# Cross-attention scores from two float16 parts in the two row halves of TensorE

### Which function is being tuned?

```python
# cross-attention; x is normalized first, and the result is added to the residual
q = (x @ Wq + bq).reshape(B, N, 16, 16)
k = (y @ Wk + bk).reshape(B, M, 16, 16)
v = (y @ Wv + bv).reshape(B, M, 16, 16)
scores = einsum('bnhd,bmhd->bhnm', q, k) * scale
attn = softmax(scores, axis=-1)
out = einsum('bhnm,bmhd->bnhd', attn, v).reshape(B, N, 256)
h = relu(out @ W1 + b1)
return h @ W2 + b2
```

### Which lines change?

q and k are scaled by powers of two (a scale from the largest key in each row, taken on VectorE) and split into two float16 parts; four products of parts fill 64 rows. The stacks of two heads stand in rows 0 to 63 and 64 to 127, and `tile_position` sends a product to its half. The exponential's factor takes the scale back. The last chunk's split goes from GpSimd to VectorE, whole q and k are stored as well (for a fallback that runs only when a flag is set; the largest q is now a second condition of that flag), TensorE's loops over the units are written out, and the stacks of the last group need not wait for the buffers of another group.

```diff
-PARTS_Q = [0, 0, 0, 1, 1, 2]
-PARTS_K = [0, 1, 2, 0, 1, 0]
-RS = 6 * DH
+PARTS_Q = [0, 0, 1, 1]
+PARTS_K = [0, 1, 0, 1]
+SW = 4 * DH
+SCORE = 2.0 ** -Q_TOP / math.sqrt(DH)
...
+        def rows_of(r, e):
+            return slice(e * SW + r * DH, e * SW + (r + 1) * DH)
...
-                for h in range(2):
-                    hh = 2 * hf + h
-                    mm = pe.matmul(bank(2 * (i % 3) + h, QC, n), kst[g][:, hh, t * P:t * P + n], qst[g][:, hh, ds(qc * QC, QC)],
-                                   start=True, stop=True)
+                for e in range(2):
+                    half = slice(e * SW, (e + 1) * SW)
+                    mm = pe.matmul(bank(2 * (i % 3) + e, QC, n), kst[g][half, hf, t * P:t * P + n], qst[g][half, hf, qc * QC:qc * QC + QC],
+                                   start=True, stop=True, tile_position=(e * SW, 0))
                 mm.then_inc(c_mm, 1)
...
-            with pe.Fori(1, NQ) as qc:
-                pe.wait_ge(st_q0, 96 * qc + 96)
+            for qc in range(1, NQ):
+                pe.wait_ge(st_q0, 128 * qc + 128)
                 cross_unit(qc, 0, qc, False)
             for g in range(1, NG):
-                pe.wait_ge(st_ld[g], 12 * 16)
-                cross_unit(NQ * g, g, 0, False)
-                with pe.Fori(1, NQ) as qc:
+                pe.wait_ge(st_ld[g], 16 * 16)
+                for qc in range(NQ):
                     cross_unit(qc + NQ * g, g, qc, False)
...
-                if g == 3:
-                    sp.wait_ge(c_mm, 2 * MT * NQ * 2)
-                for r in range(6):
-                    k_stack(sp, g, r).then_inc(st_ld[g], 16)
-                    q_stack(g, r, 0, T, st_ld[g])
+                for r in range(4):
+                    for e in range(2):
+                        k_stack(sp, g, r, e).then_inc(st_ld[g], 16)
+                        q_stack(g, r, e, 0, T, st_ld[g])
...
-                for j in range(3):
+                for j in range(2):
                     sp.dma_start(q_parts[j, :, u * QC:u * QC + QC].rearrange("(c p) t -> p c t", c=KD),
-                                 q_bf[:, j]).then_inc(q_stored, 16)
+                                 q_hl[:, j]).then_inc(q_stored, 16)
+                sp.dma_start(q_whole[:, u * QC:u * QC + QC].rearrange("(c p) t -> p c t", c=KD), qf).then_inc(q_stored, 16)
...
-                ch.link(dve.tensor_copy(q_bf[:, 0], qf))
-                ch.link(dve.tensor_tensor(qf, qf, q_bf[:, 0], ALU.subtract))
-                ch.link(dve.tensor_copy(q_bf[:, 1], qf))
-                ch.link(dve.tensor_tensor(qf, qf, q_bf[:, 1], ALU.subtract))
-                dve.tensor_copy(q_bf[:, 2], qf).then_inc(q_split, 1)
+                ch.link(dve.tensor_copy(q_hl[:, 0], qf))
+                dve.tensor_tensor(q_hl[:, 1], qf, q_hl[:, 0], ALU.subtract).then_inc(q_split, 1)
+                ch.link(dve.tensor_reduce(qmost[:, 1:2], qf, AX.XY, ALU.max, apply_absolute_value=True))
+                ch.inc(dve.tensor_tensor(qmost[:, 0:1], qmost[:, 0:1], qmost[:, 1:2], ALU.max))
...
+            def key_scale():
+                dve.wait_ge(k_evac, 2 * len(KCH))
+                ch.link(dve.tensor_reduce(kmax[:, :], kf, AX.X, ALU.max, apply_absolute_value=True))
...
+                dve.tensor_tensor(qbias[:, :], cols[:, XBQ:XBQ + KD], qscale[:, :], ALU.mult).then_inc(ks_ok, 1)
...
             total(0)
+            key_scale()
...
             last_res()
+            split_q(NQ - 1)
...
             ch.link(dve.tensor_reduce(small[:, 1:2], rmin[:, :, :], AX.XY, ALU.min))
-            dve.tensor_scalar(small[:, 0:1], small[:, 1:2], LEAST_RECIPROCAL, None, ALU.is_lt).then_inc(bad_ok, 1)
+            ch.link(dve.scalar_tensor_tensor(out=small[:, 1:2], in0=qmost[:, 0:1], scalar=Q_MOST, in1=small[:, 1:2], op0=ALU.is_le, op1=ALU.min))
+            dve.tensor_scalar(small[:, 0:1], small[:, 1:2], -1.0, 1.0, ALU.mult, ALU.add).then_inc(bad_ok, 1)
```

More of the change, by code:

```diff
@@ L46 @@
 KCH = [(0, 400), (400, 400), (800, 400), (1200, 401)]
-PARTS_Q = [0, 0, 0, 1, 1, 2]
-PARTS_K = [0, 1, 2, 0, 1, 0]
-RS = 6 * DH
+PARTS_Q = [0, 0, 1, 1]
+PARTS_K = [0, 1, 0, 1]
+SW = 4 * DH
+HP = G // 2
+MP = M + 1
+K_TOP = 13
+Q_TOP = 15
+Q_MOST = 6.0e4
+SCORE = 2.0 ** -Q_TOP / math.sqrt(DH)
+EXPONENT = 0x7F800000
 EPS = 1e-5
@@ L55 @@
 PI_IN = 3.14159250
-TAIL_LINKS = 34
+TAIL_LINKS = 33
 LEAST_RECIPROCAL = 1e-30
@@ L99, in sem @@
             return ctx.enter_context(nc.semaphore(name))
-        k_parts = nc.dram_tensor("k_parts", [3, D, M], BF16, kind="Internal").ap()
-        q_parts = nc.dram_tensor("q_parts", [3, D, T], BF16, kind="Internal").ap()
+        k_parts = nc.dram_tensor("k_parts", [2, D, M], F16, kind="Internal").ap()
+        q_parts = nc.dram_tensor("q_parts", [2, D, T], F16, kind="Internal").ap()
+        k_whole = nc.dram_tensor("k_whole", [D, M], F32, kind="Internal").ap()
+        q_whole = nc.dram_tensor("q_whole", [D, T], F32, kind="Internal").ap()
         x_rows = nc.dram_tensor("x_rows", [T, 2 * D], F32, kind="Internal").ap()
@@ L128, in layer @@
         kneg = sb("kneg", [P, KD])
+        kmax = sb("kmax", [P, KD])
+        kscale = sb("kscale", [P, KD])
+        qscale = sb("qscale", [P, KD])
+        qbias = sb("qbias", [P, KD])
+        qmost = sb("qmost", [P, 2])
         stats = sb("stats", [P, TPC, 6])
@@ L146, in layer @@
         wo_s = w1e[:, 15872:16128]
-        k_bf = w1e[:, 5120:5120 + 4864].bitcast(BF16)[:, 0:3 * KD * M].rearrange("p (j c m) -> p j c m", j=3, c=KD)
+        k_hl = w1e[:, 5120:5120 + 2 * M].bitcast(F16).rearrange("p (j c m) -> p j c m", j=2, c=KD)
         xo = duo[:, 0:4096].rearrange("p (t n) -> p t n", t=NT)
@@ L172, in layer, with stack @@
         w2_x = arena[:, 15360:16384].rearrange("p (f n) -> p f n", f=NF1)
[L173 to L180, removed]
+        q_hl = w1e[:, 13824:13824 + 1024].bitcast(F16).rearrange("p (j c n) -> p j c n", j=2, c=KD)
+        def stack(base):
+            return base.bitcast(F16).rearrange("p (h n) -> p h n", h=HP)
+        qst = [stack(w1e[:, 8324:8324 + T])] + [stack(arena[:, c:c + T]) for c in (4096, 0, 6144)]
+        kst = [stack(w1e[:, 6720 + 2:6720 + 2 + MP])] + [stack(arena[:, c:c + MP]) for c in (11396, 8192, 12998)]
         gp = pbuf[:, :, :].rearrange("p a n -> p (a n)")[:, 0:M]
         gpT = pbuf[:, 2:4, :].rearrange("p a n -> p (a n)")[:, 0:MT * P].rearrange("p (t n) -> p t n", n=P)
-        gq, gk = qst[2][:, 0, :], kst[2][:, 0, :]
+        gq, gk, gq_t = arena[0:DH, 0:T], arena[0:DH, T:T + M], arena[0:DH, 4096:4096 + P]
         def p_slot(i):
@@ L269, in layer @@
         b2_added = sem("b2_added")
+        ks_ok = sem("ks_ok"); m_q = sem("m_q")
         f_tr = sem("f_tr"); f_xT = sem("f_xT"); f_h = sem("f_h"); f_relu = sem("f_relu"); f_y = sem("f_y"); f_res = sem("f_res")
@@ L291, in layer, with k_stack @@
         b2_b, bv_b, br_b = rows[:, 0:D], rows[:, D:2 * D], rows[:, 2 * D:]
-        def k_stack(eng, g, r):
-            return eng.dma_start(kst[g][r * DH:(r + 1) * DH, :, :],
-                                 k_parts[PARTS_K[r], g * G * DH:(g + 1) * G * DH, :].rearrange("(h d) m -> d h m", d=DH))
+        def rows_of(r, e):
+            return slice(e * SW + r * DH, e * SW + (r + 1) * DH)
+        def k_stack(eng, g, r, e):
+            return eng.dma_start(kst[g][rows_of(r, e), :, 0:M],
+                                 k_parts[PARTS_K[r], g * G * DH:(g + 1) * G * DH, :].rearrange("(h e d) m -> e d h m", e=2, d=DH)[e])
         @block.sync
@@ L304, in _, with q_stack @@
                     sp.dma_start(wqkv, a["wqkv"].rearrange("w (c p) n -> p w c n", c=KD)).then_inc(ld_wqkv, 16)
-            def q_stack(g, r, c0, cn, signal):
-                sp.dma_start(qst[g][r * DH:(r + 1) * DH, :, c0:c0 + cn],
-                             q_parts[PARTS_Q[r], g * G * DH:(g + 1) * G * DH, c0:c0 + cn].rearrange("(h d) t -> d h t", d=DH)
+            def q_stack(g, r, e, c0, cn, signal):
+                sp.dma_start(qst[g][rows_of(r, e), :, c0:c0 + cn],
+                             q_parts[PARTS_Q[r], g * G * DH:(g + 1) * G * DH, c0:c0 + cn].rearrange("(h e d) t -> e d h t", e=2, d=DH)[e]
                              ).then_inc(signal, 16)
@@ L313, in _ @@
                 sp.wait_ge(q_split, u + 1)
-                for j in range(3):
+                for j in range(2):
                     sp.dma_start(q_parts[j, :, u * QC:u * QC + QC].rearrange("(c p) t -> p c t", c=KD),
-                                 q_bf[:, j]).then_inc(q_stored, 16)
+                                 q_hl[:, j]).then_inc(q_stored, 16)
+                sp.dma_start(q_whole[:, u * QC:u * QC + QC].rearrange("(c p) t -> p c t", c=KD), qf).then_inc(q_stored, 16)
                 sp.wait_ge(q_stored, 48 * (u + 2))
                 if u:
-                    sp.wait_ge(st_q0, 96 * u)
+                    sp.wait_ge(st_q0, 128 * u)
                 else:
                     sp.wait_ge(k_stored, 48)
-                for r in range(6):
-                    q_stack(0, r, u * QC, QC, st_q0)
```

(83 more changed lines are left out.)

### Where does the old version spend its time?

How to read it: one execution, slowest core, us unless ns; L and a number is a source line. 1 busy time by engine, 2 the same in 40 slices (tenths; PEclk the granted TensorE clock), 3 DMA queues, 4 the chain that set the end, 5 groups by cost and what they waited for, 6 DMA issues and landing times. The chain is left out here.

```text
span 947.5 us, 14181 instructions
## 1 busy us (share of the span) xinstructions
PE 877.4 (93%) x4844; PEld 423.7 (45%) x4845; DVE 301.4 (32%) x777; ACT 573.4 (61%) x793; POOL 144.7 (15%) x105
## 2 busy tenths in 40 slices
PE   3898999999899999999999999999799639999995
PEld 1454644545232222222222222222376539999995
DVE  5936084664713000000000000000145662333332
ACT  1786322222689999999999999999222113333332
POOL 0237761000042000000000000000000022334332
PEclk9999999999999999999999999999799859999998
DMA  9000024010108937100730000000642131111120
GB/s 251 3 0 1 1 104 86 17 50 0 51 28 111 114 36 284 71 0 0 84 36 1 0 0 1 1 0 0 203 153 70 51 130 40 56 45 51 50 57 19
DMA packets 32018, 53.43 MB, mean 56 GB/s; under 512 B 3244, under 2 KB 24368, under 8 KB 31856
## 3 DMA queue, kind: packets, MB, share of 16 engines
q1 hardware_dynamic: 25728, 37.64, 17.0%
q0 software_dynamic: 3568, 11.82, 4.4%
q10 hardware_dynamic: 2688, 3.51, 1.4%
HBM read 41.06 MB, written 12.55 MB: 57 GB/s over the span
## 5 line engine op out<-in xcount | busy, mean ns | idle before, releaser
L1087 ACT ACTIVATE pbuf<-psum 128x1024 f32<-128x1024 f32 x384 | 370.4, 1022 | 20.8 <-PE psum L707 12.8
L707 PE MATMUL psum<-pbuf,vbuf 128*17 128x512 f32 x1536 | 202.1, 598 | 2.3 <-DVE psum L1354 2.3
L694 PE MATMUL psum<-arena 96*128 (+3 forms) x624 | 165.0, 382 | 0.0
L694 PEld LDWEIGHTS psum<-arena 96*128 96x128 bf16 (+1 forms) x624 | 48.9, 99 | 167.9 <-ACT pbuf L1087 123.1
L1165 ACT ACTIVATE pbuf<-psum,duo 128x128 f32<-128x128 f32 x176 | 47.8, 382 | 104.0 <-PE psum L904 104.0
L566 PE MATMUL psum<-arena 128*128 (+2 forms) x384 | 89.8, 384 | 8.1 <-POOL arena L398 7.3
L1010 ACT ACTIVATE pbuf<-psum 128x1024 f32<-128x1024 f32 x32 | 32.7, 1023 | 93.1 <-PE psum L566 93.1
L904 PEld LDWEIGHTS psum<-vbuf,duo 128*128 128x128 f32 x704 | 84.6, 197 | 1.0
L904 PE MATMUL psum<-vbuf,duo 128*128 128x128 f32 x704 | 84.8, 280 | 0.0
L1364 DVE COPY arena<-psum 128x512 f32<-128x512 f32 x12 | 8.3, 692 | 236.0 <-PE psum L707 236.0
L914 PE MATMUL psum<-arena,pbuf 128*128 x336 | 76.0, 379 | 0.0
(11 more groups left out here) (224 smaller groups left out, 825.0 us busy)
## 6 DMA issues: line engine op xcount, KB each, us to landing
w1e<-in_w SPq DMA_DIRECT2D x2, 4096.0 KB, 18.2
arena<-in_w SPq DMA_DIRECT2D x8, 1024.0 KB, 11.3
arena<-q_parts SPq DMA_DIRECT2D x18, 256.0 KB, 18.7
arena<-k_parts SPq DMA_DIRECT2D x18, 200.1 KB, 17.3
q_parts<-w1e SPq DMA_DIRECT2D x12, 256.0 KB, 2.7
k_parts<-w1e POOLq DMA_DIRECT2D x3, 800.5 KB, 5.6
res<-in_x SPq DMA_DIRECT2D x4, 512.0 KB, 15.6
x_rows<-pbuf SPq DMA_DIRECT2D x4, 512.0 KB, 3.1
```

Of the source, the lines that this page charges most:

```text
L694: mm = pe.matmul(bank(2 * (i % 3) + h, QC, n), kst[g][:, hh, t * P:t * P + n], qst[g][:, hh, ds(qc * QC, QC)], start=True, stop=True)
L707: mm = pe.matmul(psum[32 * h:32 * h + VW, 6, :], vx[0:n, t, hh * VW:(hh + 1) * VW], p_slot(2 * t + h // 2)[0:n, (h % 2) * QC:(h % 2) * QC ...
L1087: act.activation(p_slot(i)[0:n, :], psum[0:n, pair:pair + 2, :].rearrange("p b n -> p (b n)"), ACT.Exp, scale=1.0 / math.sqrt(DH)).then_in ...
```

### How fast was the old version?

| | before |
|---|---|
| time, median of 3 runs | 951.99 us |
| the profiled execution's span | 947.5 us |
| granted TensorE clock, mean | 0.971 |
| TensorE products busy | 877.4 us (93%) |
| ScalarE busy | 573.4 us (61%) |
| VectorE busy | 301.4 us (32%) |
| GpSimd busy | 144.7 us (15%) |

### What did the forecast say?

The prediction took ScalarE to bound the cross stage, so only its idle time could be won: 11.5 us in the 15 later units and 2.5 us in the first. 952.0 - 14 = 938 us, range 930 to 945 us.

### Faster or slower?

New time over old: 0.965, so faster.

The kernel takes 917.62 us after the change (median of 4 runs, 915.35 to 919.14) against 950.5 us before (4 runs, 948.77 to 952.32): a ratio of 0.965, interval 0.9627 to 0.9673.

The account below looks back on a forecast made before the run.

Parts of the forecast that it names:

- Four score products of a key tile: Cross stage, TensorE: two heads' scores overlapping in the row halves cost about 0.5 us in place of 0.96 us.
- ScalarE sets the pace: Cross stage: ScalarE needs 0.969 us an exponential, 1.94 us a tile, without a gap; only its idle time can be won.
- The sum: Whole kernel: 952.0 us less 14 us won from ScalarE's idle time in the cross stage gives 938 us.
- the idle time of the 15 later units: Cross stage, ScalarE: 0.77 us of idle time won in each later unit, 11.5 us in all.
- the first unit: Cross stage's first unit: ScalarE waits 2.29 us and 1.68 us at worst beside the self-attention tail; 2.5 us counted as won.
- Splits, scale and larger stores: Self stage or behind a full ScalarE: splits, key scale and larger stores were counted as nothing.
- the operation ahead of the flag: One more operation before the flag, claimed to add some tenths of a microsecond.
- The other side: Cross stage, TensorE: switching row halves drains it, 0.56 us more in each of 208 tiles, near 1,068 us; slower given 0.05.
- if the halves merely don't overlap: Cross stage, TensorE: without overlap of the two row halves the time stays near 951 us; within 0.5% given 0.10.

### Why was the prediction wrong?

The forecast was 938 us and the measured time 917.62 us. The direction and the mechanism on TensorE held; the reading of which engine set the pace did not, and it hid more than half of the gain.

- **Four score products of a key tile cost about 0.5 us in place of 0.96 us, if the two row halves overlap.** Right: 0.53 us. With both products of a pair sent through the same 64 rows, and all else of the change left in, they took 0.97 us again and the cross stage 425.9 us, against 390.8 us with the halves and 423.4 us before the change. The main cause of the measured gain is therefore the overlap of the two row halves, which took four score products from 0.96 to 0.53 us; float16, the smaller stacks and the written-out loops give nothing by themselves. This is what the Trainium skill states in TensorEngine Tiling (Array Packing), Key Properties: different tiles of the array can run products in parallel, and here the trace agrees (0.53 us for four).
- **ScalarE sets the pace, with 0.969 us an exponential and no gap, so no more than its idle time can be won.** This step failed. TensorE set the pace: its tile took 1.95 us, it was busy in 100.0 of 100 us, and the two exponentials of a tile took 1.95 us with it. ScalarE's own time is about 0.917 us, after the change as before it. In the kernel before, with the value products of odd tiles cut to a quarter of their columns and nothing else changed, the exponentials came 0.916 us apart and the kernel took 927.6 us. The other way round, sending both score pairs of each tile twice in the kernel after brought TensorE to 1.96 us a tile, the exponentials back to 0.968 us and the time to 950.4 us (one run). TensorE's traffic by itself does not slow ScalarE: with half more score products, and a tile of 1.73 us, the exponentials' ends stayed 0.917 us apart.
- **The sum.** The term that is missing is the distance between exponentials: 15 units of 26 exponentials, each 0.053 us sooner, are about 21 us that the forecast did not hold. Its own terms came out near: the idle time of the 15 later units was forecast at 11.5 us and gave about 9 us, what is left when the 21 us are taken from 388.6 less 358.7 us; the first unit was forecast at 2.5 us and gave 2.7 us (34.8 to 32.1 us).
- **Splits, scale and larger stores cost nothing, and the operation ahead of the flag some tenths.** Near: the first cross exponential came 1.3 us later in the profiled execution, and the stretch behind the stage was 0.8 us longer.
- **The other side.** The forecast's way to a slower kernel was that the switch of row halves drains TensorE, so that each product costs its full 0.38 us and four 1.53 us. That does not happen here: four took 0.53 us. That the time stays near 951 us if the halves merely don't overlap was right for the stage: with both products in one half it took 2.5 us longer than before the change.

The trace of before held the answer. That ScalarE ran without a gap was read from a row that merges sixteen exponentials, and 0.969 us is a mean over unlike distances. Four of these sixteen, each read by itself, and TensorE's value products beside them:

```profile
312.48 1.02 ACT L1087 ACTIVATE pbuf<-psum 128x1024 f32<-128x1024 f32 x1
313.40 1.02 ACT L1087 ACTIVATE pbuf<-psum 128x1024 f32<-128x1024 f32 x1
314.44 1.02 ACT L1087 ACTIVATE pbuf<-psum 128x1024 f32<-128x1024 f32 x1
315.36 1.02 ACT L1087 ACTIVATE pbuf<-psum 128x1024 f32<-128x1024 f32 x1
```

```profile
311.36 1.05 PE L707 MATMUL psum<-pbuf,vbuf 128*17 128x512 f32 x8
313.31 1.05 PE L707 MATMUL psum<-pbuf,vbuf 128*17 128x512 f32 x8
```

Inside a tile the second exponential starts 0.92 us behind the first, 0.10 us before that one ends. The first of the next tile starts 1.04 us later, about 0.02 us after its predecessor has ended: there is a gap in every tile, too short to show in the merged row. What it waits for is not its scores. It starts 0.07 to 0.08 us after the end of the value products of two tiles before (312.41 and 314.36, by TensorE's modelled ends), which set free the buffer that it writes: the kernel makes the exponentials of a tile wait for the values of the tile two before it. More such buffers were not tried; as TensorE had no idle time to give, they would hardly have helped.

The first four of the cross stage wait for no value products. The first and the fourth, before the change:

```profile
241.66 1.03 ACT L1087 ACTIVATE pbuf<-psum 128x1024 f32<-128x1024 f32 x1
244.38 1.06 ACT L1087 ACTIVATE pbuf<-psum 128x1024 f32<-128x1024 f32 x1
```

Their ends are 2.75 us apart (242.69 to 245.44), 0.917 us for each of three steps. 26 times 0.917 us is 23.8 us, and the unit then measured was 23.91 us. In the Trainium skill, ScalarE: Activation LUTs, What ACT_TABLE_LOAD costs, activations back to back overlap by about 93 ns; by that an exponential of 1,022 ns comes every 0.929 us, an estimate, close to the 0.917 us measured here.

### What carries over to other kernels?

An engine that shows no idle time need not set the pace: where instructions overlap, a late input or a buffer set free late shows as less overlap and as a gap of some hundredths of a microsecond, which a merged row hides. Take an engine's own distance, from end to end, from a place where it waits for nothing, and compare it with the distance in the steady stretch; where the two differ, another engine sets the pace, and time saved on that engine counts until the own distance is reached. Where two engines need nearly the same time for a tile, work out both before saying which one binds: here TensorE's tile took 1.95 us and two exponentials 1.83 us, and 0.12 us a tile is about 25 us in 208 tiles, an estimate, of the 32.6 us that the stage gained.

### What did the runs show of the hardware?

- A pair of 64-row products of 512 columns in the two row halves costs no more than one product alone: two pairs between the values took 0.53 us, three 0.75 us, four 0.97 us, and four single products through one half 0.97 us too. That is 0.22 us a pair or a single product, and 0.09 us of the tile that does not grow with them.
- Half more score products, read and written while ScalarE reads other banks, left the distance of the exponentials' ends as it was (0.917 us, and 0.916 us without them).
- In a row of exponentials without waits the starts run ahead of the ends, 0.905 against 0.916 us apart, and the records grow from 1.02 to 1.19 us. So the mean record was longer after the change (1,081 ns, before 1,022 ns) though each exponential took less time.
- TensorE's busy time in the stage fell while the granted clock did not: it was 1.00, the upper of the two levels (2.4 GHz), in each 100 us from 300 to 600 us, with 92.6 us of 100 busy after and 100.0 before. The windows, of the kernel after and of the one before (us of the window, TensorE's products busy, their weight loads, VectorE, ScalarE, GpSimd, then the granted clock):

```profile
400.00:500.00 100.00, 92.63 (x672) 19.65 (x670) 9.05 (x24) 99.95 (x110) 0.00 (x0) 1.00 0.00 1
```

```profile
400.00:500.00 100.00, 100.00 (x618) 24.26 (x618) 7.79 (x20) 96.13 (x102) 0.00 (x0) 1.00 0.25 28
```
